# Rows of a decoder loaded at the front, an expert stage without index copies, and five products of zeros on TensorE

**Trace summary.** One profiled execution on the slowest core, in us unless ns is written; L12 is line 12 of the kernel. 1 busy time (PEld: TensorE's weight loads), 2 busy tenths in 40 slices (PEclk: granted clock), 3 DMA queues, 4 the chain that ended last, 5 costly groups with the idle time before them and its releaser, 6 DMA issues.

```text
span 471.2 us, 10950 instructions
## 1 busy us (share of the span) xinstructions
PE 388.4 (82%) x3227; PEld 301.4 (64%) x3228; DVE 311.4 (66%) x962; ACT 229.1 (49%) x590; POOL 176.7 (38%) x273
## 2 busy tenths in 40 slices
PE   5899899978999999999998984414989898988800
PEld 2566466565888788877876653403988788887800
DVE  2799699877666765677564366793676665665606
ACT  3455455563555455544643154532655555555504
POOL 5222232200100010000101203075599999999733
PEclk9999899999999999999999995555899999999965
DMA  5868211910456655675500505001122323223344
GB/s 136 214 152 203 55 27 38 375 58 0 133 147 191 183 137 140 183 178 156 133 1 21 160 0 170 8 6 25 25 32 36 40 37 40 35 32 40 29 128 129
DMA packets 35795, 45.17 MB, mean 96 GB/s; under 512 B 12000, under 2 KB 28896, under 8 KB 35632
## 3 DMA queue, kind: packets, MB, share of 16 engines
q1 hardware_dynamic: 29600, 40.44, 31.6%
q0 software_dynamic: 6160, 4.28, 7.1%
HBM read 38.74 MB, written 6.42 MB: 96 GB/s over the span
## 4 chain that ended last, share of the span: by engine, by line
PE 57%; DMA 10%; DVE 9%; issue 8%; POOL 7%; ACT 3%; SPq 2%; DVEq 2%; POOLq 1%; ACTq 1%
PE PS L1079 9%; PE PS L1060 9%; PE PS L1032 9%; PE PS L1007 5%; PE PS L1044 4%; PE PS L1261 4%; DMA xg<-x_rows,gs 3%; DMA accumulated<-ys,ss 3%; PE PS L967 3%; PE PS L1148 2%; DMA xT<-in_xT 2%; PE PS L998 2%; POOL accumulated L660 2%; POOL turned L623 2%; POOL ss L640 2%
## 5 line engine op out<-in xcount | busy, mean ns | idle before, releaser
L1261 PE MATMUL PS<-xgT,arena 128*128 128x128 f32 x560 | 72.1, 284 | 0.0
L1261 PEld LDWEIGHTS PS<-xgT,arena 128*128 128x128 f32 x560 | 67.9, 198 | 1.7
L660 POOL DMA_INDIRECT accumulated<-ys,ss x35 | 56.1, 1604 | 9.1 <-POOL ss L640 2.3
L765 ACT ACTIVATE mid<-PS,nm 128x500 f32<-128x500 f32 x48 | 32.0, 674 | 55.3 <-DVE nm L1414 55.3
L1401 DVE COPY turned<-PS 128x500 f32<-128x500 f32 x48 | 32.5, 677 | 37.1 <-PE PS L1032 37.0
L577 POOL TENSOR_TENSOR rm_all<-rs,nm 128x1 f32<-128x1 f32 x16 | 3.7, 231 | 133.3 <-DVE nm L1414 133.3
L1032 PE MATMUL PS<-ident,arena 125*128 125x125 f32 x384 | 51.2, 274 | 2.3 <-ACT turned L751 1.6
L1694 DVE SCALAR_TENSOR_TENSOR turned<-PS,b1c,turned 128x128 f32<-128x128 f32 x140 | 39.5, 345 | 16.1 <-ACT turned L909 12.0
L1060 PEld LDWEIGHTS PS<-arena,mid 125*64 125x64 f32 x768 | 43.0, 137 | 8.4 <-issue 8.3
L909 ACT ACTIVATE turned<-PS,b1c 128x128 f32<-128x128 f32 x140 | 40.0, 369 | 14.5 <-PE PS L1261 14.5
L1032 PEld LDWEIGHTS PS<-ident,arena 125*128 125x128 f32 x384 | 41.3, 141 | 7.4 <-issue 2.8
(11 more groups left out here) (218 smaller groups left out, 718.8 us busy)
## 6 DMA issues: line engine op xcount, KB each, us to landing
arena<-in_ctx SPq DMA_DIRECT2D x32, 672.0 KB
w1s<-in_L_ffn_W SPq DMA_DIRECT2D x8, 512.0 KB, 7.1
arena<-in_ctx SPq DMA_DIRECT2D x32, 78.0 KB
arena<-in_L_ffn_W SPq DMA_DIRECT2D x8, 256.0 KB, 4.8
wide<-accumulated SPq DMA_DIRECT2D x8, 256.0 KB, 3.8
accumulated<-zero SPq DMA_DIRECT2D x1, 1024.0 KB, 13.3
x_rows<-xnT SPq DMA_DIRECT2D x1, 1024.0 KB, 5.6
accumulated<-xnT SPq DMA_DIRECT2D x1, 1024.0 KB, 7.3
```

The lines of the kernel that those rows point to most:

```text
L660: pool.indirect_dma_start(accd[u], bass.IndirectOffsetOnAxis(ap=ss[:, u], axis=0), ys[:, u], None, bounds_check=top_row, oob_is_err=False, ...
L1261: last = pe.matmul(PS[:, 1 + 2 * u + half, c * P:(c + 1) * P], w1t[:, u, half * F + c * P:half * F + (c + 1) * P], xgT[:, u], start=True, ...
```

**Timings so far.**

| what | us |
|---|---|
| median of three runs (470.49 to 472.69) | 472.53 |
| the profiled execution: its time, its span | 472.99, 471.2 |
| TensorE busy, share of the span | 388.4, 82% |
| VectorE busy | 311.4, 66% |
| ScalarE busy | 229.1, 49% |
| GpSimd busy | 176.7, 38% |
| TensorE busy in 340 to 455 us (most of the expert stage) | 95.52 of 115 |
| GpSimd busy in 340 to 455 us | 98.50 of 115 |

**Task.**

```python
x = _layernorm(x + attn(x, Wq, Wk, Wv, Wo, bo, proj))
    # phi(q), phi(k) = exp(q.proj - max) * exp(-|q|^2/2) + eps
    # out = phi(q) (phi(k)^T v) / (phi(q) sum(phi(k)) + EPS);  out @ Wo.T + bo
x = _layernorm(x + xattn(x, ctx_1024, w_sim, b_sim, W_qv, b_qv))
probs = softmax(gelu(norm(x @ Wr1 + br1) * ln_scale + ln_bias) @ Wr2 + br2)
# the two largest of 8, divided by their sum, are the gates of a row
for e in range(8):
    x1, x2 = split(x @ W1[e] + b1[e])
    y += gate[e] * ((x1 * gelu(x2)) @ W2[e] + b2[e])
x = _layernorm(x + y)
```

**Change tried.** All of x is loaded at the front: the turned rows in three loads (pair 0, pairs 1 to 3, the rest) and the straight rows in two, into the residual's tile, where GpSimd adds the output bias four pairs at a time. Two constants of the output projection are loaded from ScalarE's queue. TensorE's and VectorE's loops over the 16 pairs are written out. Before TensorE's first real products it makes five 128x128 products of zeros. In the expert stage the indices are used where they lie, rows and results have four buffers, and the scatter follows the gather by six tiles instead of five. Each row has two places in memory, one for each of its experts, so results are stored there without adding. The last stage adds both to the rows: GpSimd the first, VectorE the second.

```diff
-    accd = [nc.dram_tensor(f"accumulated{i}", (NT, D), F32, kind="Internal").ap() for i in range(2)]
-    x2d = nc.dram_tensor("x2_rows", (NT, D + E), F32, kind="Internal").ap()
+    RING = 4
+    yd = nc.dram_tensor("expert_rows", (2 * NT, D), F32, kind="Internal").ap()
+    x2d = nc.dram_tensor("x2_rows", (2 * NT, D + E), F32, kind="Internal").ap()
...
+        WARM = 5
+        XT_PARTS = [(0, 1), (1, 4), (4, PAIRS)]
...
+            def load_xT(i):
+                first, end = XT_PARTS[i]
+                sp.dma_start(xT[:, first:end].rearrange("p t (b i) -> p t b i", b=2)[:, :, :, 0:T],
+                             a["xT"][:, first:end]).then_inc(xT_loaded[i], 16)
+
+            sp.wait_ge(xT_cleared, 1)
+            load_xT(0)
             for dst, src in CONSTS:
                 sp.dma_start(dst, src).then_inc(consts_loaded, 16)
-
-            def load_x(t, k):
-                if not before(t, 2):
-                    sp.wait_ge(a_key_feat, t - 1)
-                    sp.wait_ge(a_xb, t - 1)
-                sp.dma_start(xT[:, k, :].rearrange("p (b i) -> p b i", b=2)[:, :, 0:T],
-                             a["xT"][:, t, :, :]).then_inc(xT_loaded[k], 16)
-                for b in range(2):
-                    sp.dma_start(xn_in[b * HALF:b * HALF + T, k, :], a["x"][2 * t + b]).then_inc(x_loaded[k], 16)
+            load_xT(1)
+            sp.wait_ge(zero_made, 1)
+            for b in range(2):
+                pads = slice(b * HALF + T, (b + 1) * HALF)
+                sp.dma_start(res[pads], zero[pads].unsqueeze(1).broadcast_to([HALF - T, PAIRS, D])).then_inc(x_loaded, 16)
+                sp.dma_start(res[b * HALF:b * HALF + T],
+                             a["x"].rearrange("(t b) i d -> b i t d", b=2)[b]).then_inc(x_loaded, 16)
+            load_xT(2)
...
-            sp.dma_start(accd[1].rearrange("(p t) d -> p t d", t=PAIRS),
-                         zero[:, :].unsqueeze(1).broadcast_to([P, PAIRS, D])).then_inc(d_zeroed, 16)
+            for b in range(2):
+                pads = slice(b * HALF + T, (b + 1) * HALF)
+                sp.dma_start(yd.rearrange("(p n) d -> p n d", p=P)[pads],
+                             zero[pads].unsqueeze(1).broadcast_to([HALF - T, 2 * PAIRS, D])).then_inc(d_zeroed, 16)
...
-            for dst in (x2d[:, 0:D], accd[0]):
-                sp.dma_start(dst.rearrange("(p t) d -> p t d", t=PAIRS), x2[:, :, :]).then_inc(d_rows_stored, 16)
+            rows2 = x2d.rearrange("(p c t) d -> p c t d", p=P, c=2)
+            for c in range(2):
+                sp.dma_start(rows2[:, c, :, 0:D], x2[:, :, :]).then_inc(d_rows_stored, 16)
             sp.wait_ge(r_gates, 1)
-            sp.dma_start(x2d[:, D:].rearrange("(p t) e -> p t e", t=PAIRS), gates[:, 0]).then_inc(d_gates_stored, 16)
-
-            def load_sum(i, q):
+            for c in range(2):
+                sp.dma_start(rows2[:, c, :, D:], gates[:, 0]).then_inc(d_gates_stored, 16)
+
+            sp.wait_ge(d_zeroed, 32)
+            for r in range(RING):
+                sp.wait_ge(scattered[r], 16 * ((KT - r + RING - 1) // RING))
+            for q in range(PAIRS // QT):
                 part = slice(q * QT, (q + 1) * QT)
-                sp.dma_start(wide[:, i, part],
-                             accd[i].rearrange("(p t) d -> p t d", t=PAIRS)[:, part]).then_inc(sums_loaded[q], 16)
-
-
-            first, then = KT % 2, 1 - KT % 2
-            sp.wait_ge(added[first], 16 * ((KT + 1 - first) // 2))
-            for q in range(2):
-                load_sum(first, q)
-            sp.wait_ge(added[then], 16 * ((KT + 1 - then) // 2))
-            for q in range(2):
-                load_sum(then, q)
-            for q in range(2, PAIRS // QT):
                 for i in range(2):
-                    load_sum(i, q)
+                    sp.dma_start(wide[:, i, part],
+                                 yd.rearrange("(p c t) d -> p c t d", p=P, c=2)[:, i, part]).then_inc(sums_loaded[i][q], 16)
...
+            pool.wait_ge(out_weights_loaded, 16 * len(OUT_CONSTS))
+            pool.wait_ge(x_loaded, 64)
+            for q in range(PAIRS // QT):
+                part = res[:, q * QT:(q + 1) * QT]
+                pool.tensor_tensor(part, part, bo_b[:, :].unsqueeze(1).broadcast_to([P, QT, D]), ALU.add).then_inc(a_x_biased, 1)
+                key_epsilon(q, q % 2)
+            for t in range(PAIRS // QT, PAIRS):
+                key_epsilon(t, t % 2)
...
-            top_row = pool.to_reg(NT - 1)
-
-
-
-            def copy_gather_index(k, u):
-                if not before(k, 2):
-                    pool.wait_ge(gathered[u], 8 * (k - u))
-                pool.tensor_copy(gs[:, u], gidx[:, bass.ds(k, 1)]).then_inc(f_gather_index, 1)
-
-            def copy_scatter_index(k, u):
-                if before(k, 1):
+            top_row = pool.to_reg(2 * NT - 1)
+            LAG = 6
+
+            def gather(k):
+                r = k % RING
+                if k >= RING:
+                    pool.wait_ge(f_rows_turned, k - RING + 1)
+                    pool.wait_ge(f_gates_kept, k - RING + 1)
+                pool.indirect_dma_start(xg[:, r], None, x2d, bass.IndirectOffsetOnAxis(ap=gidx[:, k:k + 1], axis=0),
+                                        bounds_check=top_row, oob_is_err=False).then_inc(gathered[r], 16)
+
+            def scatter(k):
+                r = k % RING
+                pool.wait_ge(f_scaled, k + 1)
+                if k == 0:
                     pool.wait_ge(r_index, 2)
-                if not before(k, 2):
-                    pool.wait_ge(added[u], 8 * (k - u))
-                pool.tensor_copy(ss[:, u], sidx[:, bass.ds(k, 1)]).then_inc(f_add_index, 1)
-
-            LAG = 5
-
-            def gather(k, u):
-                pool.wait_ge(f_gather_index, k + 1)
-                if not before(k, 2):
-                    pool.wait_ge(f_rows_turned, k - 1)
-                    pool.wait_ge(f_gates_kept, k - 1)
-                if not before(k, LAG):
-                    copy_scatter_index(k - LAG, (u - LAG) % 2)
-                pool.indirect_dma_start(xg[:, u], None, x2d, bass.IndirectOffsetOnAxis(ap=gs[:, u], axis=0),
-                                        bounds_check=top_row, oob_is_err=False).then_inc(gathered[u], 16)
-
-            def scatter(k, u, last=False):
-                pool.wait_ge(f_scaled, k + 1)
-                pool.wait_ge(f_add_index, k + 1)
-                if not last:
-                    copy_gather_index(k + LAG + 1, (u + LAG + 1) % 2)
-
-                pool.indirect_dma_start(accd[u], bass.IndirectOffsetOnAxis(ap=ss[:, u], axis=0), ys[:, u], None,
-                                        bounds_check=top_row, oob_is_err=False, compute_op=ALU.add).then_inc(added[u], 16)
-
-            def expert_tile(k, u, last=False):
-                gather(k, u)
-                if before(k, LAG):
-                    copy_gather_index(k + 1, 1 - u)
-                else:
-                    scatter(k - LAG, (u - LAG) % 2, last)
+                pool.indirect_dma_start(yd, bass.IndirectOffsetOnAxis(ap=sidx[:, k:k + 1], axis=0), ys[:, r], None,
+                                        bounds_check=top_row, oob_is_err=False).then_inc(scattered[r], 16)
 
             pool.wait_ge(r_index, 1)
             pool.wait_ge(d_rows_stored, 32)
-            pool.wait_ge(d_gates_stored, 16)
-            pool.wait_ge(d_zeroed, 16)
-            copy_gather_index(0, 0)
-            tiles(pool, KT - 1, 2, expert_tile, head=LAG + 3)
-            expert_tile(KT - 1, (KT - 1) % 2, last=True)
-            for k in range(KT - LAG, KT):
-                copy_scatter_index(k, k % 2)
-                scatter(k, k % 2, last=True)
+            pool.wait_ge(d_gates_stored, 32)
+            for k in range(KT + LAG):
+                if k < KT:
+                    gather(k)
+                if k >= LAG:
+                    scatter(k - LAG)
 
             for q in range(PAIRS // QT):
                 part = slice(q * QT, (q + 1) * QT)
-                pool.wait_ge(sums_loaded[q], 32)
-                pool.tensor_tensor(x2[:, part], wide[:, 0, part], wide[:, 1, part], ALU.add).then_inc(o_sum, 1)
+                pool.wait_ge(sums_loaded[0][q], 16)
+                pool.tensor_tensor(x2[:, part], x2[:, part], wide[:, 0, part], ALU.add).then_inc(o_first_sum, 1)
...
+            pe.wait_ge(zero_made, 1)
+            for _ in range(WARM):
+                pe.matmul(psW[:, 0:P], zero[:, :], zero[:, :], start=True, stop=True)
...
+                for i, (first, end) in enumerate(XT_PARTS):
+                    if t == first:
+                        pe.wait_ge(xT_loaded[i], 16)
                 if not before(t, 1):
                     pe.wait_ge(a_squared, t)
                     pe.wait_ge(a_v_kept, 2 * t)
-                pe.matmul(psQ[:, 0:3 * P], xT[:, k], wqkvT[:, :, :].rearrange("p a b -> p (a b)"),
+                pe.matmul(psQ[:, 0:3 * P], xT[:, t], wqkvT[:, :, :].rearrange("p a b -> p (a b)"),
...
```

(152 more changed lines are left out.)

**Estimate beforehand.** TensorE's order, broken by loads, was taken to bound self-attention, and later GpSimd the expert stage. The terms -0.8 - 2.8 - 1 - 16 + 1 gave about -20 us, or 453 us, range 446 to 461 us.

**Outcome.** The kernel now needs 4.6% less time.

The kernel after took 450.23 us (median; 450.04 to 452.93) beside 472.61 us for the kernel before: a ratio of 0.9541, with a 95% interval of 0.9496 to 0.9585. The prediction was 453 us, 446 to 461. The profiled execution took 452.93 us, the longest of those timed, with a span of 450.9 us; its rows therefore account for 20.3 us, not for the whole difference of medians of 22.4.

What follows compares the result with a forecast made beforehand.

Steps and rivals of the forecast that it cites:

- The expert stage was bound by GpSimd and TensorE would be the bound again at about 2.85 us: Expert stage: GpSimd's index copies every 3.39 us set the later pace; after the change TensorE does, at about 2.85 us.
- 29 tiles times 0.54 us, 16 us: Expert stage: some 29 tiles each save 0.54 us as TensorE becomes the bound, 16 us in all.
- The index copy's 0.72 us is the copy itself: Expert stage, GpSimd: of the 3.39 us between index copies, 0.72 us is the copy itself.
- The forecast's case for the other side: Expert stage: half a microsecond moves into the next gather, 3.4 us stays, x delays the first tile 5 us: 476 us.
- Four buffers were named in one breath with the copies and given no price: Expert stage: no copies, four buffers and stores instead of sums together make TensorE the bound, about 2.85 us a tile.
- The front saves 4.6 us, 3.6 by loads and 1 by zeros less GpSimd's wait for x: Self-attention: whole loads remove waits of 2.8 and 0.8 us; zeros less GpSimd's wait for x give 1 us.
- GpSimd's wait would take only some 1 us of the saving: Front: GpSimd waits for all of x before the first key features, counted as a cost of 1 us.
- The products of zeros give back up to 1.9 us: Front: if zeros raise TensorE's pace in time, its first four products give back up to 1.9 us.
- The end costs 1 us: Last stage: all loads wait for all stores and VectorE adds once more, plus 1 us.

**Why the prediction was right, and where it was wrong.**

The forecast was 453 us by a sum of -20 us; the kernel took 450.23 us, 22.4 us less than before, ratio 0.9541 (0.9496 to 0.9585). **The main cause of the gain is that the expert stage changed its bound: GpSimd's 3.4 us a tile gave way to TensorE's 2.79 us, and the 35 tiles' turns now spread over 96.17 us instead of 115.55 us.** With the expert and last stages changed alone and the old front kept, the kernel took 453.34 us, 4.2% less than before.

1. *The expert stage was bound by GpSimd and TensorE would be the bound again at about 2.85 us: right.* From 340 to 415 us TensorE was busy 67.16 of 75 us before and 75.00 after, GpSimd 67.86 before and 54.14 after. A tile needs 1.02 us for the gather, 1.02 us for the scatter and 0.30 us ahead of each on GpSimd, 2.64 us, under TensorE's 2.79.

2. *29 tiles times 0.54 us, 16 us: too small, by 3.4 us.* The stage gained 19.38 us. The forecast took one late pace of GpSimd, 3.39 us, against 2.85 for 29 tiles. Over all 35 turns the means are 3.40 us before and 2.83 us after, and there are 34 steps: 0.57 us each.

3. *The index copy's 0.72 us is the copy itself: wrong.* A copy of one index column takes 0.19 us when GpSimd is quiet; the long one started 0.52 us before the summing scatter in front of it had ended (the copy started at 414.47 us; the scatter is the row below). The two lengths overlap and may not be added.

```profile
413.39 1.60 POOL L660 DMA_INDIRECT accumulated<-ys,ss  x1 [0.17 <-POOL gs L633]
```

With the copies removed (and GpSimd's loop written out) the kernel took 465.96 us and the stage gained only 6.6 of its 19.4 us: gather and summing scatter, now 0.30 us apart, still filled 3.24 us. The forecast's case for the other side was that the half microsecond beyond a quiet copy would move into the next gather; it did not, as that gather took 1.04 us right behind a summing scatter. Stores instead of sums, 1.02 us instead of 1.59, gave another 6.5 us. The Trainium skill's page "DMA: Bandwidth & Descriptors", section "SWDGE vs HWDGE vs iDMA", says that the descriptors of transfers issued from GpSimd are computed by software on it; the trace agrees that it holds the engine, 1.02 us for a store and 1.59 us for a sum of the same rows.

4. *Four buffers were named in one breath with the copies and given no price: the last third of the gain, in the order in which it was taken apart.* With two buffers and a lag of five tiles, but no copies and no sums, the kernel took 457.77 us, 3.02 us a tile: GpSimd had work for 2.64 us and stood 13.6 us of a stretch of 75 us for rows that were still to be turned or gates still to be kept.

5. *The front saves 4.6 us, 3.6 by loads and 1 by zeros less GpSimd's wait for x: wrong.* The waits for one pair's turned rows did go (none is left in the first 60 us). But GpSimd now waits for all of x and adds the bias to four pairs before it serves the first key features. TensorE stood 2.67 us for these and then took 1.58 and 2.71 us for products that take 0.86 and 1.88 us at full pace. In the profiled execution context attention's first product with 500 columns began 0.53 us sooner than before, not 4.6. The forecast saw this wait and priced it at some 1 us, without the slow pace behind it. With the first key features served ahead of the wait for x, the wait fell to 0.48 us, the slow products were gone, and the fourth pair began at 21.93 us instead of 24.95; that product of context attention began 3.0 us sooner than in the change as made. The kernel then took 448.86 us, ratio 0.9496 (0.9469 to 0.9523): 1.4 us less than the change as made, with overlapping intervals, so what the wait costs a typical execution is not settled; 3.0 us is the difference of two traces. It is 4.5 us less than with the old front and the same expert and last stages (453.34 us, 0.9541 to 0.9622), and these intervals lie apart. So without that wait the front saves about what was forecast for it; the step that failed is that GpSimd's wait would take only some 1 us of the saving.

6. *The products of zeros give back up to 1.9 us: they gave nothing.* Without them the kernel took 451.46 us, ratio 0.9548, and with nine 452.07 us, ratio 0.9555: both as with five (0.9541). Five zeros end at 3.63 us and the first real products begin at 5.06 us, still slow: 3.55 us for four, and 3.41 to 3.75 us in all three traces with five zeros, against 3.38 to 3.75 us in the four without zeros and 2.47 us with nine. What time zeros do save ahead, TensorE spends waiting for the same key features: 1.12 us without zeros, 2.67 us with five, 3.10 us with nine. The Trainium skill's page "TensorE: Matmul & The Clock Gate", "Part 1: The HAM clock gate", says that the idle state is the slow one, 1.2 GHz, and that activity releases it; the 2.47 us after nine zeros agree, with zeros as that activity.

7. *The end costs 1 us: the last stage cost more, and that was more than offset.* In the profiled execution the last stage takes 4.1 us longer from its first sum on: 2.11 us of wait for the second quarter's rows, since all loads now start after the last store, and VectorE's adds of 0.69 us a quarter. But the last store lands 3.2 us after TensorE's last product, not 7.0 us, since GpSimd's last scatter starts 0.27 us after its result instead of 1.4 us, and lands 2.1 us after that instead of 4.3 us. From the last turn on, this execution took 31.55 us instead of 31.2. In the five other traces with the new end it is 30.0 to 30.8 us, against 31.2 and 31.5 us in the two with the old: there the end cost nothing and saved 0.4 to 1.4 us.

So the sum came out close in part by luck, because two errors met: in the traces the expert stage gave 3.4 us more than its term, and the front 4.1 us less. Another 0.74 us, gained between the front and the first turned rows, had no term.

**What to carry to other kernels.**

Before a copy is called the bound, see whether its span overlaps that of the instruction in front of it on the same engine: then at most the part behind that instruction's end is its price. When an engine leaves the critical path, check the next two limits at once, here the length of the indirect transfer with a sum and the number of buffers; taken away one after another, copies, sums and the lack of buffers were worth a third of the gain each. Work that makes an engine start sooner is worth nothing if what it then waits for doesn't move: put the first consumer's small need ahead of the large load, and warm an engine only after that.

**What the runs showed of the hardware.**

- An indirect scatter of 128 rows of 512 bytes holds GpSimd 1.02 us as a store and 1.59 us as a sum in memory, and lands 2.3 us and 3.3 us after its issue.
- With nothing between them, two indirect transfers of GpSimd were 0.30 us apart. With an index copy between them they were 0.36 us apart: 0.2 us of copy that overlapped nothing, and 0.16 us behind it. So without its two copies GpSimd's tile went from 3.39 us only to 3.24.
- Products of zeros can raise TensorE's pace: after nine of them the first four real products took 2.47 us, against 3.38 to 3.75 without; after five, which ended 1.2 to 1.5 us before the real products, 3.41 to 3.75 us.
- The granted clock was recorded as 1.00 (2.4 GHz) in the first 12 us of every run here, although the first products of the kernel before took twice the time of the same columns later (3.75 us against 1.88 for four). There the durations tell the pace and the record doesn't. Behind the wait for key features the record does show it, from 12 to 30 us (length of the stretch, busy us and instructions of TensorE, its weight loads, VectorE, ScalarE and GpSimd, granted clock, transfer share, GB/s), first with nine zeros, then without:

```profile
12.00:30.00 18.00, 14.85 (x82) 8.91 (x82) 10.98 (x27) 6.76 (x13) 7.21 (x7) 0.81 1.08 234
```
```profile
12.00:30.00 18.00, 15.51 (x97) 9.39 (x96) 16.27 (x33) 9.04 (x21) 8.04 (x7) 1.00 1.09 231
```

The mean of 0.81 comes from a stretch at the lower level: 0.50, that is 1.2 GHz, from 18 to 22 us. TensorE had stood 3.10 us before it.
